# Latent attention and a ternary feed-forward on one core: three score banks of each kind, softmax weighing in batches on GpSimd, unrolled feed-forward

### What does this kernel compute?

```python
def attn(x, wq, wk_down, wv_down, wk_up, wv_up, wo):   # x: (2, 2048, 128) f32
    q = (x @ wq).reshape(2, 2048, 2, 4, 128)           # 8 heads, 2 KV heads
    k_lat = (x @ wk_down).reshape(2, 2048, 2, 32)      # latents of 32
    v_lat = (x @ wv_down).reshape(2, 2048, 2, 32)
    k = einsum('bkhl,ld->bkhd', k_lat, wk_up)
    v = einsum('bkhl,ld->bkhd', v_lat, wv_up)
    s = einsum('bqhrd,bkhd->bhrqk', q, k) * 128 ** -0.5
    p = softmax(where(causal, s, min), axis=-1)
    y = einsum('bhrqk,bkhd->bqhrd', p, v)
    return y.reshape(2, 2048, 1024) @ wo
def ffn(x, ...):                                       # ternary weights, 128 -> 512 -> 512 -> 512 -> 128
    h = silu(lin(x, w1)) * lin(x, w2)
    h = gelu(lin(h, h1)); h = gelu(lin(h, h2))
    return lin(h, w3)
x = x + layernorm(attn(layernorm(x), ...))
x = x + layernorm(ffn(layernorm(x), ...))
```

### What was edited?

Six PSUM banks are cut differently: three single banks for `s_max` and three for `s_t`, in place of two and two double ones. Each exponential and its wait are now for one key tile of a pair (a pair of under 512 columns stays one unit). VectorE writes the unweighted sums straight into `y_lat` and the reciprocals into `rden`; GpSimd multiplies them in place, four jobs at a time (one at a time in the last head). The record of non-zero low weight parts becomes one absolute maximum for each head. In the feed-forward the loop is written out, and the projection of the next group comes after all eight input products instead of after four.

```diff
--- before.py
+++ after.py
@@ -91,7 +91,7 @@
         W["wo_eff"] = sb("wo_eff", [P, KV, DM], F32)
         W["w_hi"] = sb("ffn_w_hi", [P, FFN_COLS], F32R)
         W["w_lo"] = sb("ffn_w_lo", [P, FFN_COLS], F32R)
-        W["w_cut"] = sb("ffn_w_cut", [P, FFN_COLS // HEADS], BF16)
+        W["w_cut"] = sb("ffn_w_cut", [P, HEADS], F32)
         W["ones"] = sb("ones", [P, 1], F32)
         W["x"] = sb("x_all", [P, TOK // P, DM], F32)
         W["s1"], W["s2"], W["sh1"], W["sh2"] = (sb("scale_" + n, [P, 4], F32) for n in ("w1", "w2", "h1", "h2"))
@@ -398,7 +398,6 @@
                 pool.memset(W["mhalf"][:, :], -0.5)
                 pool.memset(W["eps"][:, :], EPS)
                 pool.memset(W["ones"][:, :], 1.0)
-                pool.memset(W["w_cut"][:, :], 0.0)
                 pool.memset(zeros[:, :, :, :], 0.0)
                 pool.memset(W["ident"][:, :], 0.0).then_inc(p1, 1)
                 pool.wait_ge(p1, 1)
@@ -584,6 +583,7 @@
 NP_BUF = 5
 JOBS = BATCH * QG
 LEAD = 28
+WEIGH = 3
 TURN = 2
 
 
@@ -608,12 +608,25 @@
             self.tiles.append((kt, q0, at, kt >= TPG * self.g))
             at += GT - q0
         self.width = at
+
+        self.units = [self.tiles] if at < GT else [[tile] for tile in self.tiles]
         self.first = first == 0
         self.last = first + 2 == TPG * (self.g + 1)
 
 
 PAIRS = [Pair(job, first) for job in range(JOBS) for first in range(0, TPG * (job % QG + 1), 2)]
 STEPS = len(PAIRS)
+MAX_BANKS, ST_BANKS = 3, 3
+
+UNITS = [pair.units for pair in PAIRS]
+UNITS_BEFORE = [0] + list(itertools.accumulate(len(units) for units in UNITS))
+
+
+def units_before(number):
+
+    return number // STEPS * UNITS_BEFORE[STEPS] + UNITS_BEFORE[number % STEPS]
+
+
 TAIL = STEPS
 
 CHUNKS = [(job, t, c, GT if c < job % QG else (t + 1) * P)
@@ -669,15 +682,14 @@
         qs, ks, vs, mask_q, mask_k, mcols = (A[n] for n in ("qs", "ks", "vs", "mask_q", "mask_k", "mcols"))
         qk_loaded, v_loaded = A["qk_loaded"], A["v_loaded"]
         mpart = [sb(f"mpart{n}", [P, TPG, QG], F32) for n in range(2)]
-        sums = sb("sums", [P, TPG, VW], F32)
-        rden = sb("rden", [P, TPG], F32)
+        rden = sb("rden", [P, BATCH * KT], F32)
 
         w_raw = sb("ffn_w_raw", [P, FFN_COLS // HEADS], F32)
         acc_sb = [sb(f"acc_sb{n}", [VC, GT], F32) for n in range(2)]
         prob = [sb(f"prob{n}", [P, 2 * GT], F32) for n in range(NP_BUF)]
         rest = [sb(f"rest{n}", [P, 2 * GT], F16) for n in range(NP_BUF)]
-        s_max = [psum(f"s_max{n}", [P, GT]) for n in range(2)]
-        s_t = [psum(f"s_t{n}", [P, 2 * GT]) for n in range(2)]
+        s_max = [psum(f"s_max{n}", [P, GT]) for n in range(MAX_BANKS)]
+        s_t = [psum(f"s_t{n}", [P, GT]) for n in range(ST_BANKS)]
 
 
         acc = [psum(f"acc{n}", [P, GT]) for n in range(2)]
@@ -698,11 +710,10 @@
         pv_done = sem("pv_done")
         acc_copied = sem("acc_copied")
         sums_ready = sem("sums_ready")
-        y_chain = sem("y_chain")
+        y_weighed = sem("y_weighed")
         y_read = sem("y_read")
-        y_done = sem("y_done")
-
-        FREE_MAX, FREE_ST, FREE_P, FREE_Y, FREE_SUMS = 2, 2, NP_BUF, 2, 1
+
+        FREE_MAX, FREE_ST, FREE_P, FREE_Y = MAX_BANKS, ST_BANKS, NP_BUF, 2
 
         def turns(p, h, last):
 
@@ -729,7 +740,7 @@
         def take_rest(eng, number, done):
 
             n, width = number % STEPS % NP_BUF, PAIRS[number % STEPS].width
-            eng.wait_ge(exp_done, FREE_ST + number + 1)
+            eng.wait_ge(exp_done, FREE_ST + units_before(number + 1))
             eng.tensor_tensor(rest[n][:, 0:width], prob[n][:, 0:width],
                               prob[n][:, :].bitcast(BF16)[:, 1::2][:, 0:width], ALU.subtract).then_inc(done, 1)
 
@@ -756,17 +767,25 @@
                     load_w(h + 1)
                     for e in range(BATCH):
 
-                        sp.wait_ge(st_ready, h * STEPS + STEPS // BATCH * (e + 1))
+                        sp.wait_ge(st_ready, units_before(h * STEPS + STEPS // BATCH * (e + 1)))
                         load_qk(sp, A, q_dram, k_dram, h + 1, e)
                         sp.wait_ge(pv_done, FREE_P + h * STEPS + STEPS // BATCH * (e + 1))
                         load_v(sp, A, v_dram, h + 1, e)
 
                 for j in range(2):
-                    sp.wait_ge(y_chain, FREE_SUMS + 2 * ((HEADS - 1) * JOBS + j + 1))
+                    sp.wait_ge(y_weighed, BATCH * (HEADS - 1) + j + 1)
                     F.load_y(sp, j, j)
 
             @block.gpsimd
             def _(pool):
+                def weigh(h, first, jobs):
+
+                    tiles = slice(first * TPG, (first + jobs) * TPG)
+                    pool.wait_ge(y_read, FREE_Y + h * JOBS + first + jobs)
+                    y = W["y"][:, tiles, ds(h * LAT, LAT)]
+                    pool.tensor_tensor(y, y, rden[:, tiles].unsqueeze(2).to_broadcast([P, jobs * TPG, LAT]), ALU.mult)\
+                        .then_inc(y_weighed, 1)
+
                 for k in range(LAG):
                     if not on_vector(k):
                         take_rest(pool, k, rest_pool)
@@ -783,6 +802,14 @@
                             pool.tensor_tensor(W["w_lo"][:, part], w_raw[:, :],
                                                W["w_hi"][:, part].bitcast(F32), ALU.subtract)\
                                 .then_inc(w_lo_ready, 1)
+                        if h and p == WEIGH:
+                            weigh(h - 1, QG, QG)
+                        if not last and p == STEPS // BATCH + WEIGH:
+                            weigh(h, 0, QG)
+                        if last and (job := ended(p - WEIGH)) is not None:
+                            weigh(h, job, 1)
+                        if last and p == STEPS - 1:
+                            weigh(h, JOBS - 1, 1)
                         if last and p == NEXT["attention_rstd"]:
                             F.rstd_of(pool, "a", 1)
                         if last and p == NEXT["add_attention"]:
@@ -810,11 +837,13 @@
                     act.activation(acc_sb[n][:, :], acc[n][0:VC, :], ACT.Copy).then_inc(acc_copied, 1)
 
                 def exponentials(k, number):
-                    width = PAIRS[k % STEPS].width
-                    act.wait_ge(st_ready, number + 1)
                     act.wait_ge(pv_done, number + 1)
-                    act.activation(prob[k % NP_BUF][:, 0:width], s_t[k % 2][:, 0:width], ACT.Exp,
-                                   scale=ESCALE).then_inc(exp_done, 1)
+                    for u, unit in enumerate(UNITS[k % STEPS]):
+                        n = units_before(number) + u
+                        at, width = unit[0][2], sum(GT - q0 for _, q0, _, _ in unit)
+                        act.wait_ge(st_ready, n + 1)
+                        act.activation(prob[k % NP_BUF][:, at:at + width], s_t[n % ST_BANKS][:, 0:width], ACT.Exp,
+                                       scale=ESCALE).then_inc(exp_done, 1)
 
                 def body(h, last):
                     for p in range(STEPS + 1):
@@ -850,12 +879,11 @@
             def _(dve):
                 dve.sem_inc(max_done, FREE_MAX)
                 dve.sem_inc(y_read, FREE_Y)
-                dve.sem_inc(y_chain, FREE_SUMS)
 
                 def maximum(n, h):
                     job, t, c, width = CHUNKS[n % NCH]
                     dve.wait_ge(smax_ready, h * NCH + n + 1)
-                    scores, found = s_max[n % 2][:, 0:width], mpart[job % 2][:, t, c:c + 1]
+                    scores, found = s_max[(h * NCH + n) % MAX_BANKS][:, 0:width], mpart[job % 2][:, t, c:c + 1]
                     if c == job % QG:
                         dve.tensor_tensor_reduce(out=scores, in0=scores, in1=mask_q[:, GT - width:GT],
                                                  scale=1.0, scalar=LOWEST, op0=ALU.add, op1=ALU.max,
@@ -876,21 +904,14 @@
                                       ALU.max, negate=True).then_inc(nmax_ready, 1)
 
                 def weigh_sum(job, h):
-                    dve.wait_ge(y_chain, FREE_SUMS + 2 * (h * JOBS + job))
+                    tiles = slice(job * TPG, (job + 1) * TPG)
                     dve.wait_ge(sums_ready, h * JOBS + job + 1)
-                    dve.tensor_reduce(sums[:, :, :], turned_sums[job % 2][:, :, 0:VC].rearrange("p t (n c) -> p t c n", n=VPARTS),
+                    if h:
+                        dve.wait_ge(y_weighed, BATCH * (h - 1) + job // QG + 1)
+                    dve.reciprocal(rden[:, tiles], turned_sums[job % 2][:, :, LAT])
+                    parts = turned_sums[job % 2][:, :, 0:VC].rearrange("p t (n c) -> p t c n", n=VPARTS)
+                    dve.tensor_reduce(W["y"][:, tiles, ds(h * LAT, LAT)], parts[:, :, 0:LAT, :],
                                       AX.X, ALU.add).then_inc(y_read, 1)
-
-                def weigh_denominator(job, h):
-                    dve.wait_ge(y_read, FREE_Y + h * JOBS + job + 1)
-                    dve.reciprocal(rden[:, :], sums[:, :, LAT]).then_inc(y_chain, 1)
-
```

(52 more changed lines are left out.)

### Where does the old version spend its time?

How to read it: one execution, slowest core, us unless ns; L and a number is a source line. 1 busy time by engine, 2 the same in 40 slices (tenths; PEclk the granted TensorE clock), 3 DMA queues, 4 the chain that set the end, 5 groups by cost and what they waited for, 6 DMA issues and landing times. The chain is left out here.

```text
span 939.7 us, 14281 instructions
## 1 busy us (share of the span) xinstructions
PE 861.7 (92%) x4510; PEld 603.0 (64%) x4510; DVE 716.5 (76%) x1815; ACT 540.6 (58%) x754; POOL 651.4 (69%) x491
## 2 busy tenths in 40 slices
PE   5848999999999999999999999999987999999994
PEld 4424666666666666666666666666655877777773
DVE  7947688788788788788887878878874677776664
ACT  2520556556565565556655656555553777777773
POOL 3630988888898888988888889888872344444332
PEclk9975899999999999999999999999997999999998
DMA  5678030421303303033041230322001000000001
GB/s 141 188 217 296 17 85 1 101 52 34 85 16 85 76 26 85 19 83 85 1 101 31 55 85 16 86 58 73 1 1 46 23 35 32 13 29 27 33 33 46
DMA packets 25753, 59.08 MB, mean 63 GB/s; under 512 B 4704, under 2 KB 13920, under 8 KB 22368
## 3 DMA queue, kind: packets, MB, share of 16 engines
q1 hardware_dynamic: 25696, 58.35, 22.8%
HBM read 37.32 MB, written 14.20 MB: 55 GB/s over the span
## 5 line engine op out<-in xcount | busy, mean ns | idle before, releaser
L733 POOL TENSOR_TENSOR rest<-prob 128x896 f16<-128x896 f32 (+2 forms) x315 | 511.9, 1649 | 106.6 <-ACT prob L816 105.1
L816 ACT ACTIVATE prob<-s_t 128x1024 f32<-128x1024 f32 (+1 forms) x320 | 286.6, 896 | 226.9 <-PE s_t L982 122.0
L864 DVE TENSOR_REDUCE mpart<-s_max 128x1 f32<-128x512 f32 x384 | 259.3, 687 | 75.6 <-PE s_max L971 71.2
L971 PE MATMUL s_max<-ks,qs 96*128 96x512 f32 (+3 forms) x640 | 290.7, 459 | 26.0 <-DVE mpart L864 17.5
L1023 PE MATMUL acc<-prob,vs 128*99 128x512 bf16 (+3 forms) x640 | 225.2, 357 | 3.7 <-ACT qs L802 2.5
L1025 PE MATMUL acc<-rest,vs 128*99 128x512 f16 (+3 forms) x640 | 214.6, 346 | 0.0
L982 PE MATMUL s_t<-qs,ks 128*128 128x512 f32 (+3 forms) x640 | 200.8, 387 | 0.4 <-ACT prob L816 0.4
L971 PEld LDWEIGHTS s_max<-ks,qs 96*128 96x128 f32 x640 | 124.5, 196 | 75.4 <-DVE mpart L864 35.7
L860 DVE CUSTOM_DVE_ANT_0 s_max<-s_max,mask_q 128x128 f32<-128x128 f32 (+3 forms) x256 | 126.4, 494 | 35.0 <-PE s_max L971 33.9
L982 PEld LDWEIGHTS s_t<-qs,ks 128*128 128x128 f32 x640 | 121.6, 195 | 10.0 <-issue 0.6
L1025 PEld LDWEIGHTS acc<-rest,vs 128*99 128x99 bf16 x640 | 80.6, 126 | 45.0 <-issue 0.7
(11 more groups left out here) (136 smaller groups left out, 999.9 us busy)
## 6 DMA issues: line engine op xcount, KB each, us to landing
ks<-k_parts SPq DMA_DIRECT2D x48, 256.0 KB, 6.4
qs<-q_parts SPq DMA_DIRECT2D x46, 256.0 KB, 4.2
vs<-v_parts SPq DMA_DIRECT2D x16, 396.0 KB, 4.8
ql<-y_lat SPq DMA_DIRECT2D x12, 512.0 KB, 2.9
q_parts<-qh SPq DMA_DIRECT2D x16, 256.0 KB, 2.2
q_parts<-ql SPq DMA_DIRECT2D x2, 2048.0 KB, 14.8
ffn_w_raw<-in_ffn_w SPq DMA_DIRECT2D x8, 352.0 KB, 3.1
out<-f_res SPq DMA_DIRECT2D x8, 256.0 KB, 2.3
```

What stands on the lines that cost most here:

```text
L733: eng.tensor_tensor(rest[n][:, 0:width], prob[n][:, 0:width], prob[n][:, :].bitcast(BF16)[:, 1::2][:, 0:width], ALU.subtract).then_inc(don ...
L816: act.activation(prob[k % NP_BUF][:, 0:width], s_t[k % 2][:, 0:width], ACT.Exp, scale=ESCALE).then_inc(exp_done, 1)
L864: dve.reduce_max(found, scores, AX.X).then_inc(max_done, 1)
L971: pe.matmul(bank[:, 0:width], qs[e][0:SROWS, q:q + P], ks[e][0:SROWS, c * GT:c * GT + width], start=True, stop=True).then_inc(smax_ready, 1)
```

### What were the times without the change?

| What | Value |
|---|---|
| Time, median of 3 runs (lowest, highest) | 941.75 us (941.7, 943.85) |
| Profiled execution: its time, its span | 941.51 us, 939.7 us |
| TensorE busy | 861.7 us, 92% |
| VectorE busy | 716.5 us, 76% |
| GpSimd busy | 651.4 us, 69% |
| ScalarE busy | 540.6 us, 58% |
| Granted TensorE clock, mean | 0.969 |

### Did it help?

The kernel now needs 5.0% less time.

The changed kernel takes 895.31 us (median; 893.97 to 896.67) against 941.73 us for the kernel before: a ratio of 0.9502, 95% interval 0.9482 to 0.9521. The profiled execution has a span of 894.8 us, against 939.7 us.

A forecast was written before the change was run, and what follows sets the result against it. The prediction took TensorE to bound the attention, with GpSimd becoming the second limit. From 941.75 us it took 27 us of chunk waits and 6 us of feed-forward, about 909 us, with 888 to 930 us eight times in ten.

The forecast's parts named there:

- What bounds the attention: Attention: TensorE is the limit, working through its products almost without a pause; its pauses are mostly for VectorE.
- The waits won: Attention, weight loads for maximum chunks: 70% of 39 us of waiting won, some 27 us; the rest returns as waits elsewhere.
- Two reasons for one wait: Attention, chunk weight loads: 39 us of waits come from only two banks and a contended division holding VectorE 1.13 us each.
- VectorE's load: Attention: 69 us of division leave VectorE, one of two ways the change acts on TensorE's waits.
- GpSimd as the second limit: Attention: GpSimd gains near 20 us of weighing, which fits its 80 us idle, but a faster TensorE uses up the remainder.
- the strongest way to a slower kernel: Head starts: GpSimd releases rests late and TensorE stands; 20 us exposed, nothing won, about 960 us; slower overall given 0.08.
- The split exponential: Attention, ScalarE: a split pair costs about 0.16 us more; ScalarE, busy 58%, has room, and a pair's latency stays.
- The feed-forward: Feed-forward: writing out the loop saves little; the later projection saves under 1 us a group, 6 us in all.
- The hole that the prediction named: Feed-forward, before the hidden products: a hole of 0.36 us, which the later projection fills.

### Why was the prediction right, and where its sum was short?

The kernel went from 941.73 to 895.31 us mainly because TensorE no longer stands before a chunk of scores whose PSUM bank VectorE has not yet read. Before, weight loads for chunks waited 37.1 us for row maxima in seven heads (from an early point of the first to the same point of the eighth); after, the list of waits shows none, and those heads are 31.0 us shorter. In the traces the attention gave 38.5 of 44.9 us, and the later projection of the feed-forward the other 6.4 us. With the banks and the work of VectorE as before and the rest changed, the kernel took 939.09 us.

- **What bounds the attention.** The prediction said that TensorE does, with pauses that are mostly for VectorE. That held: in seven heads TensorE was busy 519.7 of 538.4 us before and 505.2 of 507.4 us after.
- **The waits won.** The prediction took 70% of 39 us of waiting as won, 27 us, and expected the rest back as waits elsewhere. This term was mis-sized: the attention gave 38.5 us. The discount was too large, since next to nothing came back: TensorE is without a matmul for 2.2 us in seven heads. And 4.9 us lay ahead of the stretch that had been read, at the start of the attention, where 28 chunks follow each other and took 20.0 us with two banks and 15.5 us with three.
- **Two reasons for one wait.** The prediction named the two banks and the division together and did not ask what each would do alone. With both undone and the rest of the change kept, seven heads took 540.7 us; with the weighing on GpSimd alone 515.1 us, with the banks alone 512.5 us, with both 507.4 us. The savings alone, 25.6 and 28.2 us, add to 53.8 us, but together they were 33.3 us: they remove largely the same waits.
- **VectorE's load.** The prediction counted 69 us of division leaving VectorE as relief. The amount was not what mattered. With banks as before and weighing on GpSimd the kernel took 908.68 us; with 88.1 us of short, needless VectorE work added in every step it took 911.46 us, with the same waits for row maxima. What stopped TensorE was one long instruction among the row maxima: a median of 1.18 us and up to 1.82 us, against 0.69 us for a row maximum, with two banks that fill meanwhile. Without the division, two banks left 10.8 of the 37.1 us of waiting in seven heads. A third bank absorbs most of such a stop: with the division put back beside three banks the loads waited 1.4 us there, and the kernel took 900.7 us.
- **GpSimd as the second limit.** It did not become one. The weighings took 17.8 us in all where near 20 us was reckoned, and the rests fell from 511.9 to 505.0 us. TensorE's matmuls waited for a rest once, for 1.1 us, as once before, for 1.2 us. So the strongest way to a slower kernel, with TensorE standing for late rests, did not appear.
- **The split exponential.** By durations the price of about 0.16 us a pair was right: two of 512 columns take 2 x 0.598 us against 1.024 us for one of 1024. But neighbours overlap, so ScalarE's busy time in this group rose by only 16.0 us, from 286.6 to 302.6 us, and in seven heads no matmul is listed as waiting for an exponential. Whole pairs in two double banks, in place of the split and three single ones, made the kernel 3.3 us slower (908.68 against 905.4 us, both with two chunk banks and the weighing on GpSimd).
- **The feed-forward.** Little from the loop and about 6 us from the later projection were reckoned; the stage gave 6.4 us. With the projection alone put back the stage took 222.6 us again (before: 221.8 us) and the kernel 903.43 us. The cause was right, but that the size fits is partly luck. The hole that the prediction named, 0.36 us ahead of a hidden product, came eight times and held 3.1 us in all. It is gone there, and 2.8 us, also in eight holes that wait for VectorE, opened among the input products, which have lost the projection between them.

With three banks, the division on VectorE still costs 5.1 us in seven heads (512.5 against 507.4 us), while the recorded waits of TensorE's matmuls for row maxima there are 1.0 us. Lined up matmul by matmul, 4.2 us of it lie right ahead of the chunks, so it is the same wait again; the record counts only the part in which no matmul ran. What stays open is what the split exponential and the third bank for transposed scores each do by themselves.

### What carries over to other kernels?

When an engine that works in order waits for another through a ring of buffers, look at the longest stop of the consumer against the depth of the ring, not at the consumer's busy share: spread work was free here, and one long instruction was not. A deeper ring and a shorter stop are two cures for one wait, so do not add their gains. Here independent work did best right ahead of the instruction that waits for a long chain; among the instructions that feed that chain it only delayed it.

### What did the runs show of the hardware?

The division of 128x128 elements, one form 64 times, took from 0.29 to 1.82 us before; the sums ahead of it, read from PSUM, took 0.535 to 0.571 us each. Two views of the kernel before (least, median and most duration in ns):

```profile
L891 DVE TENSOR_TENSOR y_lat<-sums,rden x64: 291/1182/1824, 105.4 to 715.8; 128x128 f32<-128x128 f32 x64
```

```profile
L881 DVE TENSOR_REDUCE sums<-acc x64: 535/565/571, 103.6 to 715.0; 128x132 f32<-128x396 f32 x64
```

The division has both inputs in SBUF, and GpSimd reads SBUF for most of the time. The Trainium skill, "SBUF — State Buffer", section "Who interferes with whom", says that a VectorE instruction with two SBUF inputs contends with a GpSimd instruction that reads SBUF, that the later of the two blocks fully, and that reductions do not contend on this chip. The trace agrees: 62 of the 64 divisions before began while a rest ran on GpSimd, and each ended 0.145 to 0.153 us after that rest did; the other two, with no GpSimd instruction running at their start, took 0.291 us. The needless maxima that one run added in every step, each with one SBUF input, took 0.252 to 0.285 us beside the same GpSimd work. No run took GpSimd's work away. A division beside a rest, whose 1.89 us end at 414.65 us, and one without:

```profile
412.76 1.89 POOL L733 TENSOR_TENSOR rest<-prob 128x1024 f16<-128x1024 f32 x1
...
413.01 1.79 DVE L891 TENSOR_TENSOR y_lat<-sums,rden 128x128 f32<-128x128 f32 x1
...
715.81 0.29 DVE L891 TENSOR_TENSOR y_lat<-sums,rden 128x128 f32<-128x128 f32 x1
```
